# A fused graph layer and mixture of experts on one core: the last chunk of nodes is normalised later in the edge pipeline, and the loads of receivers are asked for ahead of its store

## The edit

On ScalarE, the last chunk of nodes (19) no longer goes ahead of the rows of group 10. Its eight activations now come behind all of group 10's rows by direction and behind the copy of group 8's aggregate; `take_upd(8)` follows them, and the chunk's second half is stored behind that. The store of chunk 18's second half stands at the head of `add_own_rows(19)` and moves with it. On SyncE, the wait for the store of chunk 19 now comes behind the load of the receivers of group 11 and the load of the embedding of group 12; both still come behind the wait for the store of chunk 18. The instructions are the same in number and in kind.

```diff
@@ SyncE
                     next_embedding(c // 2)
                     if c > 2:
                         next_receivers(c // 2 - 1)
+            next_receivers(STEPS - 1)
+            next_embedding(STEPS)
             for a in range(2):
                 sp.wait_ge(x1_out[(NC - 1) % RING][a], 16 * ((NC - 1) // RING + 1))
             sp.sem_inc(stored, 1)
-            next_receivers(STEPS - 1)
-            for g in range(STEPS, EG):
+            next_receivers(STEPS)
+            for g in range(STEPS + 1, EG):
                 next_embedding(g)
                 next_receivers(g)
             constants.wait(sp)
@@ ScalarE
             for g in range(1, STEPS):
                 add_own_rows(2 * g)
                 radial_hidden(g + 1)
-                if g + 1 == STEPS:
-                    add_own_rows(2 * g + 1)
-                    store_rows(NC - 1, 1)
                 next_rows(g + 1)
                 rows_by_direction(g + 1, (0, 1))
                 take_agg(g - 1)
                 if g + 1 < STEPS:
                     add_own_rows(2 * g + 1)
                 rows_by_direction(g + 1, (2, 3))
+                if g + 1 == STEPS:
+                    add_own_rows(2 * g + 1)
                 take_upd(g - 1)
+            store_rows(NC - 1, 1)
             for g in range(STEPS, EG + 1):
                 if g + 1 < EG:
                     radial_hidden(g + 1)
```

## The computation

```python
# x: 20000 x 256 nodes; 10000 edges sorted by receiver dst
n = layernorm(x)
s, v = n[:, :64][src], n[:, 64:].reshape(-1, 64, 3)[src]
sh1 = sqrt(3) * edge_attr_3 / (norm(edge_attr_3) + 1e-9)
h = silu(edge_attr_8 @ fc_w1 / sqrt(8))
w = (h @ fc_w2 / sqrt(64)).reshape(-1, 5, 64)
dot, crs = einsum('eui,ei->eu', v, sh1), cross(v, sh1[:, None, :])
m0 = (w[:, 0] * s + w[:, 3] * dot / sqrt(3)) / sqrt(2)
m1 = (w[:, 1, :, None] * s[:, :, None] * sh1[:, None, :] + w[:, 2, :, None] * v
      + w[:, 4, :, None] * crs / sqrt(2)) / sqrt(3)
agg0, agg1 = segment_sum(m0, dst) / 16, segment_sum(m1, dst) / 16
x = x + n + concat(agg0 @ lin_w0 / 8, (agg1 @ lin_w1 / 8).reshape(-1, 192))
# then x = x + top-1 mixture of 8 experts (256 -> 1024 -> 256, relu) on layernorm(x)
```

## Baseline

| | |
|---|---|
| median of 3 runs | 1419.08 us |
| lowest, highest | 1413.65, 1420.54 us |
| the profiled execution | 1418.93 us, span 1417.1 us |
| PE busy over the span | 1220.0 us (86%) |
| DVE busy | 1005.7 us (71%) |
| ACT busy | 954.8 us (67%) |
| POOL busy | 1006.8 us (71%) |

### Profiler output for the unedited kernel

How to read it: one execution, slowest core, us unless ns; L and a number is a source line. 1 busy time by engine, 2 the same in 40 slices (tenths; PEclk the granted TensorE clock), 3 DMA queues, 4 the chain that set the end, 5 groups by cost and what they waited for, 6 DMA issues and landing times.

```text
span 1417.1 us, 26819 instructions
## 1 busy us (share of the span) xinstructions
PE 1220.0 (86%) x7869; PEld 1068.4 (75%) x7870; DVE 1005.7 (71%) x2164; ACT 954.8 (67%) x2127; POOL 1006.8 (71%) x913
## 2 busy tenths in 40 slices
PE   2487678888899146999999999999999999999995
PEld 0244344555565036999999999999999999999995
DVE  7999997998799894756657555755755575556754
ACT  3789897886566364767667666766666776666673
POOL 6888778876588205767778767777776787678874
PEclk9977766999999587999999999999999999999998
DMA  9789996555667003533434333433423352233333
GB/s 326 224 277 284 275 219 168 74 77 111 183 211 266 2 10 95 111 45 47 110 45 84 75 46 46 109 49 49 111 46 44 46 116 46 45 48 52 53 54 40
DMA packets 131810, 153.02 MB, mean 108 GB/s; under 512 B 17218, under 2 KB 118658, under 8 KB 131606
## 3 DMA queue, kind: packets, MB, share of 16 engines
q0 software_dynamic: 51328, 64.07, 28.8%
q1 hardware_dynamic: 58758, 66.60, 14.6%
q10 hardware_dynamic: 21648, 21.49, 4.5%
HBM read 98.30 MB, written 53.81 MB: 107 GB/s over the span
## 4 chain that ended last, share of the span: by engine, by line
PE 56%; issue 2%; ACT 2%; POOL 1%; DMA 1%; DVE 0%; ACTq 0%; POOLq 0%
PE f_ps_y L1713 28%; PE f_ps_h L1701 26%; PE f_ps_x L1691 2%; ACT y_all L1651 1%; DMA sg<-stat_rows,idx_now 1%; ACT h_hi L1640 0%; ACT h_all L1641 0%; POOL xg L1446 0%; POOL sg L1452 0%; ACT f_xn L1625 0%; POOL out L1585 0%; DVE clean_end L1828 0%; DVE clean_end L1827 0%; ACT f_xn L1602 0%; DVE y_sum L1808 0%
## 5 line engine op out<-in xcount | busy, mean ns | idle before, releaser
L1640 ACT ACTIVATE h_hi<-f_ps_h,c_b 128x384 fp32r<-128x384 f32 (+1 forms) x416 | 236.4, 568 | 267.3 <-PE f_ps_h L1701 267.3
L1751 DVE TENSOR_TENSOR h_lo<-h_all,h_hi 128x768 fp32r<-128x768 f32 (+1 forms) x208 | 184.2, 885 | 255.8 <-ACT h_all L1641 255.1
L1713 PE MATMUL f_ps_y<-w_hi,h_hi 128*128 128x256 f32 x1136 | 325.4, 286 | 0.0
L1713 PE MATMUL f_ps_y<-w_hi,h_lo 128*128 128x256 f32 x1136 | 320.5, 282 | 0.0
L1713 PE MATMUL f_ps_y<-w_lo,h_hi 128*128 128x256 f32 x1136 | 319.2, 281 | 0.0
L1563 POOL DMA_INDIRECT out<-clean,put_now x156 | 257.1, 1648 | 56.7 <-issue 47.0
L1701 PE MATMUL f_ps_h<-x_hi,w_hi 128*128 128x384 f32 (+1 forms) x832 | 270.9, 326 | 9.4 <-issue 3.4
L1446 POOL DMA_INDIRECT xg<-out,idx_now x156 | 186.8, 1197 | 127.2 <-issue 119.6
L1701 PE MATMUL f_ps_h<-x_lo,w_hi 128*128 128x384 f32 (+1 forms) x832 | 268.0, 322 | 0.0
L1701 PE MATMUL f_ps_h<-x_hi,w_lo 128*128 128x384 f32 (+1 forms) x832 | 268.0, 322 | 0.0
L1641 ACT ACTIVATE h_all<-f_ps_h,c_b 128x384 f32<-128x384 f32 (+1 forms) x416 | 237.6, 571 | 0.0
(11 more groups left out here) (241 smaller groups left out, 2270.3 us busy)
## 6 DMA issues: line engine op xcount, KB each, us to landing
shared<-out SPq DMA_DIRECT2D x40, 512.0 KB, 4.2
w_raw<-in_w SPq DMA_DIRECT2D x16, 1024.0 KB, 5.2
xin<-in_x SPq DMA_DIRECT2D x24, 512.0 KB, 7.9
out<-xin ACTq DMA_DIRECT2D x24, 512.0 KB, 5.4
shared<-in_x SPq DMA_DIRECT2D x16, 512.0 KB, 5.3
out<-shared ACTq DMA_DIRECT2D x16, 512.0 KB, 5.0
dst_row<-in_dst SPq DMA_DIRECT2D x20, 256.0 KB, 4.9
xg<-out,idx_now POOLq DMA_INDIRECT x156
```

The lines of the kernel that those rows point to most:

```text
L1640: nc.scalar.activation(h_hi[:, f, :n * P], ps_h[:, f % SLOTS, :n * P], ACT.Relu, bias=b1[:, e, f:f + 1])
L1713: ins = nc.tensor.matmul(ps_y[:, i], x[:, f, i * P:(i + 1) * P], weights[s][:, w], start=i != 1 and f == 0 and n == 0, stop=f == KF - 1 an ...
L1751: tt(h_lo[:, pair, :n * P], h_all[j % 2][:, :, :n * P], h_hi[:, pair, :n * P].bitcast(F32), ALU.subtract).then_inc(h_lo_ready, 1)
```

## Expected

It took a ring of TensorE's sum, ScalarE's copy and TensorE's transform and weights as the bound. Of 3.7 us removed, partly offset by a later store, it expected 2 to 3.7, say 3: 1416 us, range 1409 to 1421.

## Timing with the edit

About level: a run takes 0.25% less time than it did.

| | before | after |
|---|---|---|
| median of 20 runs each | 1417.52 us | 1412.90 us |
| lowest, highest | 1411.57, 1420.54 | 1411.38, 1415.42 |
| runs above 1416 us | 11 of 20 | 0 of 20 |
| the profiled execution, its span | 1418.93, 1417.1 us | 1412.72, 1410.9 us |
| PE busy | 1220.0 us | 1214.2 us |

The ratio of the times is 0.9975, with a 95% interval from 0.9965 to 0.9984: 3.5 us, or 2.3 to 5.0. The two medians lie further apart, 4.6 us, and the two means 3.4 us. The lowest runs are the same within 0.2 us; what has gone are the runs above 1416 us. The only engine whose busy time changed is TensorE, by 5.8 us with the same instructions: it worked more of them at the full clock.

A forecast was written before the change was run, and what follows sets the result against it.

The forecast's parts named there:

- the likeliest class: Whole kernel: time within 0.5% of before, chance 0.77, against 0.15 for faster and 0.08 for slower.
- The wait removed: ScalarE takes group 8's sum late, behind chunk 19: 3.7 us removed, out of TensorE's 4.84 us gap.
- The wait added: Chunk 18's second-half store leaves near 224 us, group 10's receivers land near 233.5, its messages start near 236, not 233.3.
- the ring: TensorE sums group 8, ScalarE copies it, TensorE transforms it and makes group 10's weights: 2 to 3.7 us gained, say 3.
- an earlier rise of the clock: TensorE behind the shorter gap: if its clock rises sooner, one or two us more gained.
- The limit after the change: At VectorE's next start, which had 3.13 us of slack, TensorE's ring still gives most of the gain back.
- chunk 19's own work: Chunk 19's own 4.1 us on ScalarE fall where ScalarE waited.
- The strongest way to the other side: Late store and receiver loads share DMA, taking twice as long: group 10's messages 8 us late, 1427 us; slower's chance 0.08.

The follow-up runs named there:

- the first four experiments: Kernel before with four filler matmuls in the gap, 1413.93 us; SyncE's part alone, 1417.77; ScalarE's part alone, 1413.30; changed kernel with chunk 18's store early, 1413.54.

## Looking back

### Why the prediction was right, and where some of its steps were not

**The main cause.** The change gained 3.5 us (ratio 0.9975) because it closes a gap of 4.84 us on TensorE, between the sum of edge group 8 and its transform, behind which TensorE worked at the half clock (1.2 instead of 2.4 GHz). In the old order the clock came back after a time that differed from execution to execution. In the profiled execution of before, of 1418.93 us, the granted clock was 0.50 from 227.6 to 244.7 us and TensorE worked for the last 16 of these 17 us: transform, edge weights, embedding product and sum of group 9 took 17.88 us. In another execution of the same program, of 1412.38 us, the clock was back 3.3 us after the transform began and the four took 11.69 us. With the old order kept and only four matmuls that compute nothing put into that gap, the median fell from 1416.79 to 1413.93 us (ratio 0.9977, 0.9961 to 0.9993), and in its profile the clock held at 1.00 and the four took 10.15 us. That run shows the cause, since ScalarE took the sum 3.0 us late there too. In the eight executions that were profiled, the time outside the stretch from group 9's to group 11's messages is 1383.2 to 1384.8 us, so their differences lie inside it. Why the clock returned early or late is not known, and the slowest runs of before (up to 1423 us) were not among the profiled.

The Trainium skill, in TensorE: Matmul & The Clock Gate, section What's actually happening, says that an activity monitor sets the array's clock by how busy TensorE has been, at half when it has been idle. The traces agree with the two levels, 1.00 and 0.50, and with a fall behind the gap. The same section says that the window of this monitor is free-running and "doesn't reset when your kernel starts"; that one program got its clock back at different places fits this, but does not prove it.

**How the mixture makes the mean.** 11 of 20 runs of before lay above 1416 us, with a mean of 1418.8; the other nine had a mean of 1413.5, and the 20 runs of the changed kernel 1413.0, none above 1416. So against a quick execution of before the change is worth 0.5 us; against the others 5.8. The mean difference is 0.5 + 11/20 x 5.3 = 3.4 us. The cut at 1416 us is a convenience: these 20 runs have a hole there, but the 35 runs of before made with the first four experiments fill the range from 1412.9 to 1423.0 us without one.

**The time and the direction** came as forecast: 3 us faster against 3.5 measured, 1416 us against 1412.90, within the range from 1409 to 1421 us and within 0.5%, the likeliest class. That 3 is so near to 3.5 is luck, as the terms below show.

**The wait removed was found rightly.** The prediction said that ScalarE took the sum of group 8 3.7 us late, since chunk 19 stood ahead. After the change it takes it 0.04 us after its end. With ScalarE's new order alone the kernel took 1413.30 us; with SyncE's new order of loads alone 1417.77, against 1416.79 us of before.

**The wait added was found rightly, its price a little too high.** The prediction had the store of chunk 18 leave at 224 us, the receivers of group 10 land at 233.5 and the messages of group 10 start at 236. They were 224.54, 232.2 and 234.50: the load took 4 us where 5.5 were assumed. VectorE waited 5.13 us for it. With the store put back early that wait was gone, and the stretch from group 9's to group 11's messages took 27.33 us instead of 28.60. So the late store costs about 1.3 us in a profile; in the medians (1413.54 and 1412.90 us) nothing is seen of it.

**The step that was mis-sized is the clock, and with it the ring.** The ring is TensorE's sum, ScalarE's copy of it, and TensorE's transform and next edge weights. The prediction made 2 to 3.7 us out of it, and called an earlier rise of the clock one or two us on top. It is the other way round. Against a quick execution of the old order the new one gains only 0.6 us in that stretch (29.20 and 28.60), for it swaps one wait for another: in the old order group 10's messages waited 5.77 us for their edge weights and started 17.51 us after group 9's; in the new one they waited 5.13 us for their receivers and started 16.89 us after. Group 11's messages followed 11.7 us later in both, without idle time. The clock makes the rest, 3.8 and 5.6 us in the two executions where it stayed low (33.02 and 34.79 against 29.20). The sum came out near because the clock costs this in about half the executions only.

**The limit after the change.** The prediction had group 11's messages still held by TensorE's ring, and took its gain there. They start with no idle time before them, where they had waited 3.13 us: VectorE's own work is the limit.

**A term that the prediction put at nothing is chunk 19's own work.** It said that the 4.1 us of these activations fall where ScalarE waited. They also hold up the copies of group 8's transformed sums, which could have started when the transform ended at 227.69 us and started at 231.81. TensorE stood idle 2.36 us for them before the sum of group 9 and did that sum partly at the half clock, in 6.02 us instead of 4.61. This costs nothing in the changed kernel, where the late receivers hold VectorE. With the store put back early it is what holds: TensorE waited 2.37 us, its sum took 7.17 us, and VectorE waited 3.18 us. By VectorE's own pace of 11.7 us a group the stretch would take 23.4 us, an estimate, instead of 27.33; no run joins the early store with these copies ahead of chunk 19.

**The strongest way to the other side**, loads of receivers that take twice as long beside the late store, did not come: DMA engines were busy 0.99 of the stretch from 229 to 235 us, and the load still landed in 4 us.

What stays open: with the gap filled, 2 of 12 runs, and with the store put back, 1 of 12, were still above 1416 us. Both kernels start group 11's messages about 1.3 us earlier after group 9's than the change does, yet have no lower median. Their profiled executions were among their fastest, so where the others lose it was not seen.

### What to carry to other kernels

A gap of a few us on TensorE can cost more than its length, since what comes behind it may run at half the clock: read the durations of the same matmuls on both sides of a gap (2.05 against 3.78 us here) before pricing its removal. Where the runs of one kernel spread by more than the gain that is sought, one profile shows one case only; here 1411 to 1415 us was won out of 1412 to 1420, and a second and third profile of the kernel before would have told that ahead of any change. When a wait is moved off a ring, look at what was queued behind it on the other engines: the store that moved along took the receivers' load with it, and chunk 19 now stood in front of the copies that TensorE's next sum needs. The first of these new waits took back all but 0.6 of the 3.7 us against a quick execution, and with it gone the second one holds.

### What the runs showed of the hardware that was not expected

- The granted clock behind one and the same gap (4.44 to 4.84 us) stayed low for 3.4 us in one execution (of 1412.38 us) and for 17 us in another (of 1418.93), in which TensorE worked without a pause for the last 16 of them; in a third, of 1417.48 us with a gap of 3.96 us, for 14 us. That it returned no sooner with steady work in front of it was not expected.
- A gap of 2.36 us in the changed kernel's profile was also followed by slow matmuls (a sum of 6.02 us instead of 4.61), but cost nothing there: VectorE was the limit.
- ScalarE's queue issued a store at 224.54 us, 0.02 us after the copy started that stands eight instructions ahead of it in the program, and before the second copy and the six activations in between had begun. The Trainium skill, in Perfetto Trace Analysis, section DVE / Act Engine Instruction (TENSOR_ADD, Activation, etc), says that the sequencer is ready for the next instruction once it has pushed one into the wait queue; this row agrees. So this store did not wait for the compute in front of it to be done, only for the semaphore wait of the copies.
